# Causal attention: row sums partly moved into the fold, a new order of groups, product copies on ScalarE, maxima split on VectorE

### What is the reference?

```python
xn = layernorm(x)                                  # (1, 4096, 512)
q, k, v = split(xn @ w_qkv.T + b_qkv)              # 16 heads, rotary on q and k
attn = softmax(causal(q @ k.T / sqrt(32)))         # mask above the diagonal
a = attn @ v
h = silu(xn @ tern(w_gate).T) * (xn @ tern(w_up).T)
out = x + a + rmsnorm(h) @ tern(w_proj).T
```

### What was edited?

- The groups come in the order 1, 6, 3, 5, 0, 7, 2, 4.
- In groups 5, 6 and 7 the last off-diagonal quad is no longer added by GpSimd. The fold adds it into `den` with 16 matmuls of 128 columns against `ones_hd`. GpSimd's additions per head fall from 49 to 43.
- ScalarE, no longer VectorE, copies `pv` to `ot`. The copy stands between exponentials, one quad after the last values.
- VectorE, no longer GpSimd, splits the negated maxima, one operation after each of two maxima. The three operations that add an output are likewise spread between maxima, one quad later than before.
- The two rows of maxima are also kept off the quad behind a turn.

```diff
--- before.py
+++ after.py
@@ -766,7 +766,7 @@

 def attend(nc, K, S, out):

-    ORDER = (7, 0, 6, 1, 5, 2, 4, 3)
+    ORDER = (1, 6, 3, 5, 0, 7, 2, 4)
     QUADS = NG * (NG + 1) // 2
     OFFS = QUADS - NG
     MAXES = TPG * QUADS
@@ -780,6 +780,8 @@
     MROWS = 2
     LOADS = 7 * DMA

+    SUMMED = (5, 6, 7)
+
     quads = [(k, g, q) for k, g in enumerate(ORDER) for q in range(g + 1)]
     chunks = [(k, g, t, c) for k, g in enumerate(ORDER) for t in range(TPG) for c in range(g + 1)]
     ends = {chunks.index((k, g, TPG - 1, g)): k for k, g in enumerate(ORDER)}
@@ -790,6 +792,17 @@

         _, g, q = quads[n % QUADS]
         return q == g
+
+    def pooled(n):
+
+        _, g, q = quads[n % QUADS]
+        return q < (g - 1 if g in SUMMED else g)
+
+    POOLED = sum(pooled(n) for n in range(QUADS))
+
+    def adds(n):
+
+        return POOLED * (n // QUADS) + sum(pooled(m) for m in range(n % QUADS))

     def offs(n):

@@ -834,7 +847,7 @@
     for n in range(2 * QUADS):
         if ended(n):
             at = n + 2
-            while at in fold_after or at in turn_in or at in rows_at:
+            while at in fold_after or at in turn_in or at - 1 in turn_in or at in rows_at:
                 at += 1
             rows_at[at] = ended(n)
     assert max(rows_at) < 2 * QUADS
@@ -885,7 +898,7 @@
         turn_done = sem("turn_done")
         out_ready = sem("out_ready")
         dve_step, pool_step = sem("a_dve_step"), sem("a_pool_step")
-        pool_gate = sem("pool_gate")
+        dve_gate, nm_high = sem("dve_gate"), sem("nm_high")
         block = ctx.enter_context(nc.Block())

         def width(quad, j):
@@ -896,6 +909,10 @@
         def off_at(i, n):

             return OFFS + 2 * OFFS * i + offs(n)
+
+        def add_at(i, n):
+
+            return POOLED + 2 * POOLED * i + adds(n)

         def fold_at(i, n):

@@ -1001,12 +1018,18 @@
                     for t in range(j, TPG):
                         pe.matmul(num[t * HD:(t + 1) * HD, :], vh[h][:, TPG * g + j, :], p[:, j, t * P:(t + 1) * P],
                                   start=(g == 0 and j == 0), stop=(j == t), skip_group_check=True)
+                if g in SUMMED:
+                    for j in range(TPG):
+                        for t in range(TPG):
+                            pe.matmul(den[t * HD:(t + 1) * HD, :], K["ones_hd"][:, :],
+                                      pt[(c - 1) % RING][:, j, t * P:(t + 1) * P], start=(j == 0), stop=False,
+                                      skip_group_check=True)
                 for j in range(TPG):
                     for t in range(j, TPG):
                         last = pe.matmul(den[t * HD:(t + 1) * HD, :], K["ones_hd"][:, :], p[:, j, t * P:(t + 1) * P],
-                                         start=(j == 0), stop=(g == 0 and j == t), skip_group_check=True)
+                                         start=(j == 0 and g not in SUMMED), stop=(g == 0 and j == t), skip_group_check=True)
                 if g > 0:
-                    pe.wait_ge(sum_done, off_at(i, c))
+                    pe.wait_ge(sum_done, add_at(i, c))
                     for half in range(2):
                         for t in range(TPG):
                             last = pe.matmul(den[t * HD:(t + 1) * HD, :], K["ones_hd"][:, :],
@@ -1082,6 +1105,7 @@

         @block.scalar
         def _(act):
+            act.sem_inc(o_copied, 1)

             def rows(kk, b, k):

@@ -1095,14 +1119,21 @@
                 for j in blocks:
                     act.wait_ge(st_ready, TPG * n + j + 1)
                     if j == 0 and i is not None:
-                        if diagonal(old):
-                            act.wait_ge(fold_done, fold_at(i, old + 1))
+                        if not pooled(old):
+                            act.wait_ge(fold_done, fold_at(i, old + (1 if diagonal(old) else 2)))
                         else:
                             act.wait_ge(pv_done, off_at(i, old + 1))
-                            act.wait_ge(sum_done, off_at(i, old + 1))
+                            act.wait_ge(sum_done, add_at(i, old + 1))
                     w = width(quad, j)
                     act.activation(pt[r % RING][:, j, w], st[(TPG * r + j) % BANKS][:, w], ACT.Exp,
                                    scale=SCALE).then_inc(p_ready, 1)
+
+            def copy_products(i, n):
+
+                h, (k, g, q) = n // QUADS, quads[n % QUADS]
+                act.wait_ge(pv_done, off_at(i, n + 1))
+                act.wait_ge(fold_done, NG + 2 * NG * i + NG * h + k - 1)
+                act.activation(ot[k % 2][:, :], pv[:, :], ACT.Copy).then_inc(o_copied, 1)

             def unload_fold(i, kk, n):
                 act.wait_ge(fold_done, fold_at(i, n + 1))
@@ -1119,6 +1150,8 @@
                     if n in turn_in:
                         h, k = group(turn_in[n])
                         unload_fold(i, group0 + h * NG + k, turn_in[n])
+                    if n >= 1 and last_values(n - 1):
+                        copy_products(i, n - 1)
                     exps(i, quad0 + n + 1, n + 1, range(2, TPG))
                     if n in rows_at:
                         h, k = rows_at[n]
@@ -1128,7 +1161,6 @@
         @block.vector
         def _(dve):
             dve.sem_inc(fold_read, 1)
-            dve.sem_inc(o_copied, 1)

             def max_chunk(at, c):
                 k, g, t, kc = chunks[c]
@@ -1145,6 +1177,20 @@
                 dve.tensor_reduce(gmax[k % 2][:, :], pmax[k % 2][:, :, 0:g + 1], axis=AX.X, op=ALU.max,
                                   negate=True).then_inc(gmax_ready, 1)

+            def negate(kk, k, step):
+
+                parts, m = nm[k % 2], gmax[k % 2]
+                dve.wait_ge(gmax_ready, kk + 1)
+                if step == 0:
+                    if not isinstance(kk, int) or kk >= 2:
+                        dve.wait_ge(nmt_ready, kk - 1)
+                    dve.sem_inc(dve_gate, 1)
+                    dve.tensor_copy(parts[:, :, 0], m[:, :]).then_inc(nm_high, 1)
+                else:
+                    dve.wait_ge(nm_high, kk + 1)
+                    dve.tensor_tensor(parts[:, :, 1], m[:, :], parts[:, :, 0].bitcast(F32),
+                                      ALU.subtract).then_inc(nm_ready, 1)
+
             def group_end(p):

                 e = p - 1
@@ -1152,87 +1198,73 @@
                     return e // MAXES, ends[e % MAXES], e
                 return None

-            def copy_products(i, n):
-
-                h, (k, g, q) = n // QUADS, quads[n % QUADS]
-                dve.wait_ge(pv_done, off_at(i, n + 1))
-                dve.wait_ge(fold_done, NG + 2 * NG * i + NG * h + k - 1)
-                dve.tensor_copy(ot[k % 2][:, :], pv[:, :]).then_inc(o_copied, 1)
-
-            def add_output(own, i, h, k):
+            def add_output(own, i, h, k, step):

                 kk, g = 2 * NG * i + h * NG + k, ORDER[k]
                 products, totals = (turned[:, s, :].rearrange("p (t d) -> p t d", d=HD) for s in range(2))
-                dve.wait_ge(turn_done, kk + 2)
-                own.step(dve.reciprocal(rec[:, :], totals[:, :, 0]))
-                own.step(dve.tensor_tensor(quot[:, :, :], products,
-                                           rec[:, :].unsqueeze(2).to_broadcast([P, TPG, HD]), ALU.mult))
-                if k == 0:
-                    dve.wait_ge(y_loaded[h], DMA * (i + 1))
-                y = yh[h][:, TPG * g:TPG * (g + 1), :]
-                dve.tensor_tensor(y, y, quot[:, :, :], ALU.add).then_inc(fold_read, 1)
-                if k == NG - 1:
-                    dve.wait_ge(fold_read, kk + 2)
-                    dve.sem_inc(out_ready, 1)
+                if step == 0:
+                    dve.wait_ge(turn_done, kk + 2)
+                    own.later(dve.reciprocal(rec[:, :], totals[:, :, 0]))
+                elif step == 1:
+                    own.wait()
+                    own.later(dve.tensor_tensor(quot[:, :, :], products,
+                                                rec[:, :].unsqueeze(2).to_broadcast([P, TPG, HD]), ALU.mult))
+                else:
+                    own.wait()
+                    if k == 0:
+                        dve.wait_ge(y_loaded[h], DMA * (i + 1))
+                    y = yh[h][:, TPG * g:TPG * (g + 1), :]
+                    dve.tensor_tensor(y, y, quot[:, :, :], ALU.add).then_inc(fold_read, 1)
+                    if k == NG - 1:
+                        dve.wait_ge(fold_read, kk + 2)
+                        dve.sem_inc(out_ready, 1)

             for c in range(AHEAD):
                 max_chunk(c, c)
                 if group_end(c):
                     _, k, e = group_end(c)
                     group_max(e + 1, k, k)
+                    negate(k, k, 0)
+                    negate(k, k, 1)
             with dve.Fori(0, HEADS // 2) as i:
                 group0 = 2 * NG * i
                 steps = 2 * NG * 2
                 own = Own(dve, dve_step, i * steps)
                 for n in range(2 * QUADS):
```

(47 more changed lines are left out.)

### Where does the old version spend its time?

How to read it: one execution, slowest core, us unless ns; L and a number is a source line. 1 busy time by engine, 2 the same in 40 slices (tenths; PEclk the granted TensorE clock), 3 DMA queues, 4 the chain that set the end, 5 groups by cost and what they waited for, 6 DMA issues and landing times.

```text
span 3663.0 us, 71530 instructions
## 1 busy us (share of the span) xinstructions
PE 3262.5 (89%) x22313; PEld 2289.3 (62%) x22333; DVE 2304.6 (63%) x4040; ACT 1707.1 (47%) x3389; POOL 2319.3 (63%) x1372
## 2 busy tenths in 40 slices
PE   4767659999999799989989989998999998999998
PEld 3545448888888556656556656565565655655655
DVE  6888863333333377666666666676766766666666
ACT  3444433333333145545555555554555555555554
POOL 3454532222222267877888878887887788787887
PEclk9888879999999889999999999999999999999999
DMA  5647463111111401020220210202202012022020
GB/s 175 230 167 229 166 238 141 46 46 46 46 46 46 112 15 35 19 54 2 53 54 2 53 32 23 53 2 54 53 1 54 14 41 54 2 53 54 2 53 7
DMA packets 245964, 235.40 MB, mean 64 GB/s; under 512 B 203680, under 2 KB 203680, under 8 KB 234528
## 3 DMA queue, kind: packets, MB, share of 16 engines
q1 hardware_dynamic: 245600, 230.98, 22.8%
HBM read 142.87 MB, written 88.08 MB: 63 GB/s over the span
## 4 chain that ended last, share of the span: by engine, by line
PE 32%; POOL 20%; issue 7%; DVE 4%; POOLq 1%; ACT 1%; DMA 0%; DVEq 0%; SPq 0%; ACTq 0%
POOL acc L1208 20%; PE mx L949 8%; PE st L972 8%; PE pv L986 6%; PE misc L1006 3%; DVE pmax L1137 3%; PE misc L1002 2%; PE misc L1012 2%; PE misc L960 1%; PE misc L998 1%; ACT p L1104 1%; PE mx L952 1%; DVE quot L1168 1%; PE misc L1021 0%; PE st L975 0%
## 5 line engine op out<-in xcount | busy, mean ns | idle before, releaser
L1137 DVE TENSOR_REDUCE pmax<-mx 128x1 f32<-128x512 f32 (+3 forms) x2352 | 1372.3, 637 | 700.1 <-PE mx L949 668.7
L1208 POOL TENSOR_TENSOR acc<-acc,p 128x1024 f32<-128x1024 f32 x672 | 1596.8, 2376 | 136.1 <-POOL acc L1208 94.7
L1104 ACT ACTIVATE p<-st 128x512 f32<-128x512 f32 (+3 forms) x2308 | 1146.1, 567 | 1006.0 <-PE st L972 735.0
L949 PE MATMUL mx<-kst,qst 96*128 96x512 f32 (+3 forms) x2352 | 966.7, 414 | 105.3 <-DVE pmax L1137 81.6
L972 PE MATMUL st<-qst,kst 98*128 98x512 f32 (+3 forms) x2308 | 971.8, 421 | 25.2 <-issue 25.0
L972 PEld LDWEIGHTS st<-qst,kst 98*128 98x128 f32 x2308 | 454.0, 197 | 423.2 <-ACT p L1104 214.1
L949 PEld LDWEIGHTS mx<-kst,qst 96*128 96x128 f32 x2352 | 468.7, 200 | 219.0 <-DVE pmax L1137 135.0
L986 PE MATMUL pv<-p,vh 128*32 128x512 f32 x3584 | 492.4, 622 | 0.0
L668 PE MATMUL gu<-m_x_hi,wt 128*128 128x512 f32 x1024 | 399.8, 390 | 24.5 <-DMA wt<-w_ternary 24.5
L669 PE MATMUL gu<-m_x_lo,wt 128*128 128x512 f32 x1024 | 399.6, 390 | 0.0
L726 POOL TENSOR_TENSOR sqa<-sqa,sq 128x512 f32<-128x512 f32 x120 | 156.9, 1308 | 271.2 <-ACT sq L709 271.2
(11 more groups left out here) (113 smaller groups left out, 4090.6 us busy)
## 6 DMA issues: line engine op xcount, KB each, us to landing
qst<-qk_split SPq DMA_DIRECT2D x51, 512.0 KB, 7.9
kst<-qk_split SPq DMA_DIRECT2D x51, 512.0 KB, 12.6
qk_split<-e_hi SPq DMA_DIRECT2D x64, 256.0 KB, 2.0
qk_split<-e_lo SPq DMA_DIRECT2D x64, 256.0 KB, 2.2
wq<-w_mlp SPq DMA_DIRECT2D x9, 1536.0 KB, 9.5
w_ternary<-wqo SPq DMA_DIRECT2D x8, 1536.0 KB, 6.4
wt<-w_ternary SPq DMA_DIRECT2D x7, 1536.0 KB, 22.3
xg<-x SPq DMA_DIRECT2D x9, 1024.0 KB, 12.2
```

Source lines behind the costliest of these rows:

```text
L949: last = pe.matmul(mx[c % MX_BANKS][:, 0:w], qst[b][0:ROWS, q], kst[b][0:ROWS, kc * G:kc * G + w], start=True, stop=not diag)
L1104: act.activation(pt[r % RING][:, j, w], st[(TPG * r + j) % BANKS][:, w], ACT.Exp, scale=SCALE).then_inc(p_ready, 1)
L1137: dve.reduce_max(pmax[k % 2][:, t, kc:kc + 1], mx[c % MX_BANKS][:, 0:w], axis=AX.X).then_inc(mx_read, 1)
L1208: own.step(pool.tensor_tensor(out, a, b, ALU.add))
```

### What were the times without the change?

| what | value |
|---|---|
| time, median of 3 runs | 3667.64 us (3663.8 to 3670.11) |
| profiled execution, its own time | 3664.79 us |
| its span | 3663.0 us |
| TensorE matmul busy | 3262.5 us (89%) |
| VectorE busy | 2304.6 us (63%) |
| GpSimd busy | 2319.3 us (63%) |
| ScalarE busy | 1707.1 us (47%) |
| GpSimd's first and last addition into `acc` start at | 1301.0 and 3652.6 us |

### What did the forecast say?

The prediction took TensorE, with waits on GpSimd in between, to bound the attention stage. It summed 88 us of idle time and 40 us of clock, less 44 us of new matmuls: 3667.6 - 84 = about 3584 us, range 3530 to 3650.

### What happened to the run time?

The kernel needs nearly the same time, 0.32% more.

| | before | after |
|---|---|---|
| time, median of 16 runs each | 3664.82 us | 3677.47 us |
| ratio after to before (95% interval) | | 1.0032 (1.0025 to 1.0040) |
| span of the profiled execution | 3663.0 us | 3678.6 us |

A forecast was written before the change was run, and what follows sets the result against it.

The forecast's parts named there:

- The step that failed: Attention stage: copies of the products, moved to ScalarE, and the splits' small operations hardly touch the path; no price given.
- The added matmuls: Folds on TensorE: 48 small matmuls more per head, 768 at 58 ns, cost about 44 us.
- The idle time: TensorE in the attention stage: 7.4% idle is 175 us; half, 88 us, comes back, the rest being handoffs that stay.
- The wait for the split in GpSimd's queue: Transposes of negated maxima waited 12.7 us in 600 behind GpSimd's additions; the change takes all splits from that queue.
- The clock: TensorE in the attention stage: mean granted clock of 0.95 costs at most 118 us; a third back makes 40 us.
- The rival told in the forecast: ScalarE's in-order queue: copy delays exponentials, TensorE waits 1 us at 112 groups; near 3700 us; slower by over 0.2%: 0.13.

### Why the forecast of 3584 us was wrong

**The main cause.** The change moved the split of the maxima from GpSimd to VectorE: two operations of four numbers per partition for each group. On VectorE, those that start while GpSimd adds last until that addition ends (96 of 258), up to 2.28 us where they take 0.15 us alone. They held VectorE 183.3 us in all (129 of each, means of 827 and 594 ns), the maxima behind them came late, and TensorE, which has only three banks for maxima, waited for them: 85.6 us, and 44.0 us with the split on GpSimd. With the split alone back on GpSimd the kernel took 3624.3 us, 1.1% under the kernel before; with the split's two operations also made on VectorE in that kernel, for a result that nobody reads, it took 3675.9 us, as the whole change does (3677.5 us). So some 52 us, 1.4%, are the price of these operations on VectorE, and they turn a gain of 1.1% into a loss of 0.3%. With the split on VectorE and each of GpSimd's additions cut in two, the longest of these operations took 1.25 us and the kernel 3596.3 us.

TensorE's idle time shows about half of this price. From 1300 us to 13 us before its end the change's attention lasts 55.5 us longer than that of the kernel with the split on GpSimd (2365.5 and 2310.0 us). TensorE is idle 26 us more of it (154.5 and 128.6 us) and busy 30 us more with the same matmuls; the mean granted clock of the two executions was 0.953 and 0.957. What makes up the busy half was not taken apart.

**The step that failed.** The forecast said that the copies and "the splits' small operations hardly touch the path". It gave these operations no price. The profile before had a sign of one: VectorE's addition into `yh` (two operands in SBUF) took four times as long as its product into `quot`, of the same 128x128 elements, which reads one operand from PSUM. These groups of the kernel before, 2600 to 3200 us, were not weighed, and the waits of the maxima behind a blocked operation were no term of the sum:

```profile
L1173 DVE TENSOR_TENSOR yh<-yh,quot 128x128 f32<-128x128 f32 x33 | 38.5, 1168 | 1.3
...
L1168 DVE TENSOR_TENSOR quot<-misc,rec 128x128 f32<-128x128 f32 x32 | 9.3, 291 | 1.1
```

A VectorE operation that reads two operands from SBUF was blocked there already, behind GpSimd's additions of 2376 ns. From 2800 to 3200 us GpSimd was busy 323 of 400 us, so it was likely that an operation moved to VectorE would often meet an addition.

The Trainium skill, "SBUF — State Buffer", section "Who interferes with whom", states that VectorE and GpSimd share one pair of SBUF ports as an exclusive lock held for the whole instruction, and that a VectorE copy or cast in a two-port mode, or one with two SBUF inputs against a GpSimd instruction that reads SBUF, takes part in it while a `tensor_reduce` does not. The traces agree: the cast took up to 2283 ns and the subtraction, with two SBUF inputs, up to 2198 ns, while the group maxima, reductions from SBUF to SBUF, took 173 ns at most and the maxima read from PSUM kept their mean of 637 ns. In which mode the cast ran, no run shows.

**The added matmuls were mis-sized.** The forecast took 768 matmuls at 58 ns, 44 us. The trace holds two records for each fp32 matmul (1792 for the 896 against `acc` that the program makes), so that 58 ns is the price of a record, and the right count was 1536. They measured 77.8 us. That is 34 us too little in the sum, but it isn't what made the kernel slower: left out, they made the changed kernel 16 us slower still (3693.9 us), and put alone into the kernel before they made it 8 us faster (3653.9 us); they spare GpSimd six additions per head. The measured terms (77.8 us of matmuls, less 20 us of idle time and 33 us by the clock) would make the kernel 25 us slower, and it was 12.7 us: busy times of matmuls overlap, and don't add up exactly.

**The idle time.** Half of TensorE's 175 us of idle time, 88 us, was to come back. Over 2350 us of the attention it fell from 173.7 to 153.8 us, so 20 us came. The wait for the split in GpSimd's queue went as foreseen, 52.3 us to nothing, and was replaced by waits for VectorE. Moving the split was not even needed for it: with the split left on GpSimd, and the rest of the change made, that wait was 6.3 us. The sums in the fold aren't what shortened it (52.0 us with them alone); which of the other parts did, the new order before all, was not tried. Only with GpSimd's additions cut in two did TensorE's idle time fall to 87.9 us (of 2281.1), about the half that the forecast had expected.

**The clock.** This part was about right. The mean granted clock rose from 0.96 to 0.98. The score, maxima, `den` and `num` matmuls that both kernels have took 2229.6 us in place of 2262.1 us, 33 us less, where 40 us had been forecast.

**The rival told in the forecast** was ScalarE's queue: the copy of the products delaying exponentials. The copies took 67.6 us with no idle time before them, and TensorE's score matmuls waited 14.2 us for exponentials, where it had been nearly nothing, and their weight loads 246.1 us, where it had been 214.1. In the kernel of 3624.3 us the matmuls' wait was 18.1 us, and that kernel was faster than the one before. So this wait exists and is small; no run put the copy alone back on VectorE. The price told for it, near 3700 us, doesn't follow from its terms: 44 us of matmuls and 112 waits of 1 us are 156 us, which is near 3824 us with nothing returned. The loss came from the queue that the forecast held to be harmless.

**The spread of the output addition** looked like a loss, with 24.4 us of new waits of folds. It is a gain: with the addition made in one piece, a quad earlier, the kernel took 3746.5 us, some 70 us more.

### What carries over to other kernels?

Before a small cast or two-operand operation on SBUF moves to VectorE, look at what GpSimd does at that time: its price can be the rest of a GpSimd operation, and everything queued behind it pays. Here reductions from SBUF were spared. A group whose mean is several times that of its like from PSUM, and whose tile view shows a short minimum and a maximum as long as one GpSimd operation, is the sign. If the two must run side by side, make GpSimd's operations shorter: cut in two they cost GpSimd 128 us more, and the kernel fell from 3677 to 3596 us. Leaving the split on GpSimd gave 3624 us; both together were not tried. And count records, not source instructions, when a price comes from a trace.

### What did the runs show of the hardware?

- A VectorE copy of four numbers per partition took 0.15 us between GpSimd additions and up to 2.28 us beside one; all 96 casts and subtractions that were held up ended within 0.03 us of the addition's end. GpSimd's own additions kept a median of 2.38 us and took 2.40 us at most, no longer than in the kernel before (2.41).
- A VectorE reduction of up to 32 numbers per partition from SBUF to four in SBUF took at most 0.17 us, also in the 80 cases in which it began during such an addition.
- With additions of 1.28 us in place of 2.38 the longest stall was 1.25 us, but the median split rose from 0.16 to 0.65 us and from 0.15 to 0.83 us. Why more of them were caught (184 of 258 operations, not 96) is open; the gap between two GpSimd additions, 0.16 us or so in the timeline, is as short as the operation itself.
